# The maximum over the ffn channels as a running maximum of absolute values in spent conv rows

### What is the reference?

```python
def act_quant(x):
    scale = 127.0 / jnp.clip(jnp.max(jnp.abs(x), axis=-1, keepdims=True), 1e-05)
    return jnp.clip(jnp.round(x * scale), -128, 127) / scale

h = bit_linear(x, w1)                       # 256 -> 1024 channels, input through act_quant
h = depthwise_conv1d(h.transpose(0, 2, 1), conv_w, conv_b)   # 3 taps along the sequence
h = jax.nn.silu(h.transpose(0, 2, 1))
return bit_linear(h, w2)                    # act_quant(h) needs max |h| over the 1024 channels
...
x = _layernorm(x + _L0_ffn_ref(x, ...))
```

### What was edited?

The two reductions and the closing maximum per batch are gone. ScalarE writes |hid| of chunk m over the row `gconv[m % 4]`, which is spent once the SiLU has been read from it; its order is now evacuate chunk m, SiLU of chunk m - 1, absolute value of chunk m - 2. VectorE keeps a running maximum of these rows in `colmax[:, 0]`, seven elementwise maxima per batch, each behind the taps of a later chunk and the last two behind all taps. From chunk 4 on, an evacuation waits for the maximum that read its row, where it waited for the SiLU before. All four order tables are replaced; their digits are cut below.

```diff
--- before.py
+++ after.py
@@ -86,7 +86,8 @@
     "xhi": 2,
     "gmid": KM,
     "hid": KM,
-    "colmax": 1,
+    "habs": KM,
+    "rmax": KM - 1,
     "scale": 1,
     "scaled": len(POOL_SCALES),
     "hq": KM,
@@ -100,25 +101,26 @@
 
 MERGE = {
     "pe":
...
 }
 
 
@@ -700,7 +702,7 @@
                     yield
 
                 p = take("amax")
-                side.wait("colmax", 1)
+                side.wait("rmax", KM - 1)
                 for t in range(NT):
                     last = pe.transpose(p[:, t * P:(t + 1) * P], colmax[s][:, 0, t * P:(t + 1) * P], ident)
                 fill("amax", last)
@@ -924,17 +926,21 @@
 
                 yield from upper_parts("x3", "xhi", False)
                 act.wait_ge(taps_ready, 2)
-                for m in range(KM + 1):
+                for m in range(KM + 2):
                     if m < KM:
                         p = side.full(f"g.{m}")
                         if m >= 4:
-                            side.wait("hid", m - 3)
+                            side.wait("rmax", max(m - 4, 1))
                         done(act.activation(gconv[s][:, m % 4, :], p[:], ACT.Identity,
                                             bias=fc[:, m, TAPS_F:TAPS_F + 1], scale=fcs[:, m, 1:2]), "gmid", s)
                         yield
-                    if m >= 1:
+                    if 1 <= m <= KM:
                         side.read(f"g.{m - 1}")
                         done(act.activation(hid[s][:, m - 1, :], gconv[s][:, (m - 1) % 4, :], ACT.Silu), "hid", s)
+                        yield
+                    if m >= 2:
+                        side.wait("hid", m - 1)
+                        done(act.activation(gconv[s][:, (m - 2) % 4, :], hid[s][:, m - 2, :], ACT.Abs), "habs", s)
                         yield
                 p = side.full("scale")
                 read_by(s, "scale", act.activation(colmax[s][:, 1, :], p[:], ACT.Copy))
@@ -1390,6 +1396,16 @@
                     yield
                 yield from rest_of_x(3, "xhi")
                 vec.wait_ge(taps_ready, 2)
+                top = colmax[s][:, 0, :]
+
+                def row_maximum(m):
+                    side.wait("habs", m + 1)
+                    if m > 1:
+                        side.wait("rmax", m - 1)
+                    done(vec.tensor_tensor(top, gconv[s][:, 0, :] if m == 1 else top, gconv[s][:, m % 4, :], ALU.max),
+                         "rmax", s)
+                    yield
+
                 for m in range(KM):
                     g = side.psum(f"g.{m}")
                     c = gconv[s][:, m % 4, :]
@@ -1401,16 +1417,10 @@
                     read_by(s, f"g.{m}", vec.scalar_tensor_tensor(c[:, 0:S - 1], g[:, 1:S], fcs[:, m, 2:3],
                                                                   c[:, 0:S - 1], ALU.mult, ALU.add))
                     yield
-                    if m % 4 == 3:
-                        side.wait("hid", m + 1)
-                        n = st(vec.tensor_reduce(colmax[s][:, m // 4, :],
-                                                 hid[s][:, m - 3:m + 1, :].rearrange("p m t -> p t m"),
-                                                 AX, ALU.max, apply_absolute_value=True))
-                        yield
-                wt(n)
-                done(vec.tensor_tensor(colmax[s][:, 0, :], colmax[s][:, 0, :], colmax[s][:, 1, :], ALU.max),
-                     "colmax", s)
-                yield
+                    if m >= 3:
+                        yield from row_maximum(m - 2)
+                for m in (KM - 2, KM - 1):
+                    yield from row_maximum(m)
                 p = side.full("amax")
                 read_by(s, "amax", vec.tensor_reduce(amax2[s][:, 0, :], p[:].rearrange("p (t h) -> p t h", t=NT),
                                                      AX, ALU.max))
```

More of the change, by code:

```diff
@@ L102 @@
     "pe":
[L103 to L106, removed]
+        "100010011101101000001111111111111001001111110000100111011000111100010101010100011100110000000001"
@@ L107 @@
+        "010011111100110000101000011001101111000000100001101000010011011010011011101010100101110111001111"
+        "010011111010010111000011001001101101111101011100000010011111100110000010000000110101011111100000"
+        "10001000111111110000001111000010111101011111111010111110011111011110111001001111",
     "act":
-        "010001010000011011110100000001100011011110010010000110001001101111101111111111011000001110110100"
-        "010000000000000000100110011100101100010011001110110111001110010110101001000011001010001100111100"
@@ L110 @@
-        "011001001011001100110000110001110111010010110101101111111100011000111111011100100100010110101000"
-        "00100000000010010011111110001110111111001011111010111111101110110001101111101111110001111",
-    "dve":
[L113 to L118, removed]
+        "000101010010010011111010100001010111110100010100000000000001011001000001111011111101111100010011"
@@ new lines @@
+        "110111110011001101000010000000000101001111001001101111110000101100101101011100010001110100100010"
+        "101000010111101111100010110110010110011001100100000110011001100010000000011011111111110111000001"
+        "111011101011011011101000010101000100000010000111110001111111110111000101111100111111110110111110"
+        "0111001101011011000101111",
+    "dve":
+        "000100000111110001110000111111111101000001010110100000111100111100001011010011011010001100100000"
+        "000011110100100100100010011000000110101111111110111101010100100010010111010111111111111110001000"
+        "001100011111010100011100011000111111001111100000110001110110001000010001010000000000011000000110"
+        "101011101000010011010011110111010000000001101100110101000100110111111011101111010100001010001110"
+        "011111111111111111001010100100000111111111110100001100011111111111011111011100000000000000000000"
+        "0000000000000000000000111111111111111111111111111111111111111111",
@@ L119 @@
     "pool":
-        "000000110000100000010111011111111110111010000010000000010001110000111111111111111111000000000000"
-        "0000000000111100111111110001011101001011111001000000000000111111111111111111111100001111000111",
+        "000000111100000000101101111111101011001100001001000000000011100001111111111111111111000000000000"
+        "0000111100001000101111111111000111011100000001000100000001011111111111111111111100001111000111",
 }
```

### What does the profiler show before the change?

One profiled execution on the slowest core, in us unless ns is written; L12 is line 12 of the kernel. 1 busy time (PEld: TensorE's weight loads), 2 busy tenths in 40 slices (PEclk: granted clock), 3 DMA queues, 4 the chain that ended last, 5 costly groups with the idle time before them and its releaser, 6 DMA issues.

```text
span 480.0 us, 5912 instructions
## 1 busy us (share of the span) xinstructions
PE 399.5 (83%) x2048; PEld 311.5 (65%) x2048; DVE 346.2 (72%) x590; ACT 251.5 (52%) x510; POOL 182.6 (38%) x211
## 2 busy tenths in 40 slices
PE   3558997955968789999999998588797789999994
PEld 3436886743746576787777776366585656886683
DVE  2499969898999986472478468998599896654530
ACT  4322437344354347477852688502766535765647
POOL 4601446125353843253150342434734414730103
PEclk9969999877789789999999999795899899999998
DMA  5994100010000000000100001000000000000002
GB/s 144 253 261 126 45 0 1 2 44 1 1 0 0 1 0 1 1 2 0 43 2 1 0 2 44 0 2 1 1 0 0 0 3 1 0 1 0 1 0 89
DMA packets 17372, 12.90 MB, mean 27 GB/s; under 512 B 6759, under 2 KB 16320, under 8 KB 17344
## 3 DMA queue, kind: packets, MB, share of 16 engines
q1 hardware_dynamic: 16880, 12.32, 8.4%
q10 hardware_dynamic: 144, 0.20, 0.8%
q0 software_dynamic: 320, 0.02, 0.0%
HBM read 10.23 MB, written 2.10 MB: 26 GB/s over the span
## 4 chain that ended last, share of the span: by engine, by line
PE 46%; DVE 34%; ACT 9%; issue 4%; DMA 2%; POOL 2%; SPq 1%; POOLq 0%; ACTq 0%; DVEq 0%
PE bank L640 7%; PE bank L605 7%; PE bank L621 6%; PE bank L767 4%; PE bank L749 4%; PE bank L587 4%; DVE arena L1429 3%; PE bank L671 3%; DVE arena L1432 3%; DVE pad L1397 3%; DVE colmax L1406 3%; DVE arena L1458 3%; DVE arena L1353 3%; PE bank L738 2%; DVE pad L1401 2%
## 5 line engine op out<-in xcount | busy, mean ns | idle before, releaser
L1023 POOL TENSOR_TENSOR rstd<-vareps,halfneg 128x2 f32<-128x2 f32 x48 | 33.7, 703 | 159.5 <-ACT xn L847 78.4
L1471 DVE TENSOR_REDUCE smax<-bank 128x8 f32<-128x512 f32 x32 | 22.0, 687 | 37.0 <-PE bank L749 36.7
L621 PE MATMUL bank<-W_out_sb,arena 128*128 128x256 f32 x128 | 35.3, 432 | 6.9 <-ACT arena L960 6.9
L621 PEld LDWEIGHTS bank<-W_out_sb,arena 128*128 128x128 f32 x128 | 26.9, 217 | 13.2 <-ACT arena L960 6.9
L749 PE MATMUL bank<-kbd,arena 128*128 128x512 f32 x64 | 34.4, 619 | 0.1
L1458 DVE SCALAR_TENSOR_TENSOR arena<-pad,acs,arena 128x512 f32<-128x512 f32 x32 | 30.4, 953 | 5.6 <-POOL arena L1106 5.3
L587 PE MATMUL bank<-eye_sb,xn 128*128 128x128 f32 x128 | 22.0, 302 | 12.9 <-POOL xn L1031 9.7
L767 PEld LDWEIGHTS bank<-vbd,arena 128*128 128x128 f32 x256 | 31.3, 192 | 1.6 <-DVE arena L1485 1.2
L767 PE MATMUL bank<-vbd,arena 128*128 128x34 f32 x256 | 31.6, 270 | 0.5 <-DVE arena L1485 0.3
L1406 DVE TENSOR_REDUCE colmax<-arena 128x512 f32<-128x2048 f32 x8 | 30.1, 3766 | 2.4 <-ACT arena L937 2.2
L932 ACT ACTIVATE pad<-bank,fc,fcs 128x512 f32<-128x512 f32 x32 | 24.6, 771 | 12.5 <-PE bank L697 12.3
(11 more groups left out here) (206 smaller groups left out, 1082.6 us busy)
## 6 DMA issues: line engine op xcount, KB each, us to landing
xin<-in_x_dram SPq DMA_DIRECT2D x4, 512.0 KB, 3.8
arena<-in_L_ffn_w_dram SPq DMA_DIRECT2D x2, 1024.0 KB, 7.4
out_dram<-arena SPq DMA_DIRECT2D x8, 256.0 KB, 2.2
pad<-in_L_attn_W_in_dram SPq DMA_DIRECT2D x2, 512.0 KB, 8.1
arena<-in_L_attn_w_in_dram SPq DMA_DIRECT2D x2, 256.0 KB, 4.5
arena<-in_L_xattn_W_dram SPq DMA_DIRECT2D x1, 512.0 KB, 3.9
W_out_sb<-in_L_attn_W_out_dram SPq DMA_DIRECT2D x1, 512.0 KB, 5.7
arena<-in_dft_dram SPq DMA_DIRECT2D x2, 256.0 KB, 5.4
```

The costliest lines, as they stand in the source:

```text
L621: last = pe.matmul(p[tt // 2][:, tt % 2 * D:(tt % 2 + 1) * D], lhs[:, k, tt * P:(tt + 1) * P], weights[:, k, :], start=row is None and k = ...
L1023: done(pool.tensor_tensor(rstd[s][:, 2 * h:2 * h + 2], vareps[s][:, 2 * h:2 * h + 2], halfneg[:, 0:2], ALU.pow), "rstd", s)
```

### How fast was the old version?

| what | before |
|---|---|
| time, median of 3 runs (lowest to highest) | 482.82 us (482.21 to 483.62) |
| profiled execution, its own time | 481.83 us |
| its span in the trace | 480.0 us |
| TensorE matmul busy | 399.5 us (83%) |
| VectorE busy | 346.2 us (72%), 590 instructions |
| ScalarE busy | 251.5 us (52%), 510 instructions |
| GpSimd busy | 182.6 us (38%) |
| chain of waits, by engine | TensorE 46%, VectorE 34%, ScalarE 9% |

### What did the forecast say?

VectorE was taken to set the pace around the feed-forward layer: 2.6 us saved in each of three batches, 7.8 us, less 1.9 us for three absolute values in the tails, leaves 5.9 us, giving 477.0 us, range 469.0 to 485.0.

### Did it help?

Slower: a run takes 0.51% more time than it did.

The changed kernel takes 484.70 us (median of 6 runs, 483.92 to 486.51) against 482.67 us before (6 runs, 481.73 to 483.62). The ratio is 1.0051 with a 95% interval of 1.0034 to 1.0068: half a per cent slower, where 477.0 us was forecast.

The account below looks back on a forecast made before the run.

Parts of the forecast that it names:

- The size of a maximum: VectorE, feed-forward layer: each of 28 elementwise maxima of 128x512 takes 0.8 us, 5.6 us per batch.
- the sum over the chain: VectorE's maximum over the ffn channels: 2.6 us less per batch, counted for three batches, 7.8 us.
- The tail: After the last SiLU: one absolute value and one maximum replace a 3.8 us reduction and a 0.68 us maximum; scale sooner.
- ScalarE has the room: ScalarE, feed-forward layer: room for 32 absolute values of 0.63 us, 20 us in all; 1.9 us charged in tails.
- The order tables, left unpriced: New order tables touch every stage, can't be priced from rows; no size given, they widen the range.
- The way to the other side, 487 us: GpSimd slows maxima to 1.170 us, longer conv-row hold costs some 1 us per batch: 487 us; chance of slower 0.20.

### Why was the prediction wrong?

The forecast was 477.0 us, faster; the kernel took 484.7 us against 482.7, slower by 0.5%. The main cause has two parts. First, what VectorE saved bought nothing: with the absolute values and the hold on the conv rows (an evacuation waits until a maximum has read its row) both taken out of the changed kernel, VectorE had 12.7 us less to do than before and the kernel took 482.0 us against 482.1 (ratio 0.9991, 0.9964 to 1.0019). Second, those two additions then made the kernel slower: with them it took 484.7 us, ratio 1.0051 (1.0034 to 1.0068), 2.7 us more than without.

1. **The size of a maximum was right.** The prediction took 0.8 us, between 0.684 us undisturbed and 1.170 us beside GpSimd; the 28 maxima averaged 0.793 us, from 0.675 to 1.787 us. VectorE's busy time fell by 12.4 us. The Trainium skill, "SBUF — State Buffer", section "Who interferes with whom", says that a VectorE instruction with two SBUF inputs contends with a GpSimd instruction that reads SBUF, and that a reduction on this chip does not. The trace agrees on the first: the slowest maximum, 1.787 us, ran beside such an instruction. It agrees on the second but for some 0.2 us: the eight reductions before lay between 3.665 and 3.917 us, the two longest beside GpSimd. That the average came so near to 0.8 us is in part luck, since 0.8 was a choice between two rows.

```profile
157.61 1.61 POOL L1112 TENSOR_TENSOR arena<-arena 128x512 f32<-128x512 f32 x1
...
157.99 1.79 DVE L1405 TENSOR_TENSOR colmax<-colmax,pad 128x512 f32<-128x512 f32 x1
```

2. **The step that failed is the sum over the chain.** Because three reductions stood whole in the chain of waits, 2.6 us per batch were counted in full for three batches, 7.8 us. The chain did not bear that count: two of the three reductions belong to the second batch and one to the fourth, and the third batch has none in the chain, so two batches would have given 5.2 us. Nor did such a saving arrive: the maximum's share of the chain fell from 13.8 to 9.4 us, and it came into the two batches that had had none. With each reduction in the kernel before shortened in place and nothing added, VectorE lost 18.7 us of work and the kernel came down by 4.8 to 6.4 us, about 0.3 of it; the granted clock rose too, from 0.926 to 0.939, and what it gave is in that share. With the seven maxima in the order of before, but no absolute values and no hold, VectorE had 12.8 us less and the kernel took 484.65 us, ratio 1.0056 (1.0034 to 1.0079). The chain names the engine that was late; just behind it stood other waits. In that run VectorE's four waits for the upper parts from ScalarE and for three TensorE results rose from 12.3 to 30.5 us (that execution was 2.9 us slower than the median, so up to so much may be its own), and its last feed-forward stage took 33.6 us, where it had taken 33.5, with VectorE 3.9 us less busy. In the changed kernel VectorE's idle time rose from 133.8 to 148.7 us.

3. **The tail did not get shorter, and the changed kernel's path did not run through its end.** The prediction had a 3.8 us reduction and a maximum of 0.68 us replaced by one absolute value and one maximum after the last SiLU. In the last batch it was 4.9 us from the last SiLU's end to the last maximum's end before, and 4.7 us after. Behind the last taps VectorE first does 3.25 us of the other slot's taps and then three maxima, not one (2.28 us), and the last two absolute values stand in ScalarE's order behind SiLUs of the other slot that wait for VectorE. The chain of the changed kernel leaves this tail for 3.7 us of TensorE's products for the other slot and the residual sum behind them, which starts 0.8 us after the last maximum has ended, so an earlier end of the maxima alone would not have brought the scale forward there.

4. **"ScalarE has the room" was not enough.** The sum charged the absolute values with 1.9 us and the hold with nothing; together they cost some 2.7 us. ScalarE has idle time in sum, but its instructions start in a fixed order, and the conv rows became a shared resource. Leaving out the absolute values alone gave 483.4 us, and giving them rows of their own 483.7 us; the intervals of both ratios overlap the changed kernel's, and only both left out together, at 482.0 us, is clear of it, so the 2.7 us are not divided between them. In the order of before the hold shows large: 496.1 us with it and 486.95 without. With it the evacuations there waited 9.9 us for maxima to give rows back.

5. **The order tables, left unpriced, have no price apart from the work.** They fix in which order each engine serves the two slots. With the old work in the new tables the kernel took 498.7 us, with the new work in the old tables 499.8 us, against 482.4 and 484.7 for the matched pairs. A table serves the work it goes with. Of the 17.4 us that the new work loses in the old order, 3.6 go with the place of the last two maxima and 9.2 with the hold. Of the rest, taking out the absolute values gave 2.3 us, with overlapping intervals, and 2.6 us remain with no added ScalarE work at all. (The four come to 17.7 us, since the times of before that they were compared with differ by up to 0.5 us.)

6. **The way to the other side, 487 us, was half right.** GpSimd slowed single maxima, but not their average to 1.170 us. The longer hold on the conv rows did make the evacuations wait, 4.2 us in two waits of the changed kernel.

What stays open: the new order begins the first batch's feed-forward stage 17.8 us later than the old one and makes most of it good by the last batch. No run mixed the two orders, so it isn't shown what part of the lost gain goes with that start: the equal times without the two additions may hide a gain from the maxima and a price of the order. The clock has a part that no run separates either. The ten executions of that kernel went from 480.4 us at a mean granted clock of 0.951 to 486.7 at 0.923, most lay at 0.944, and the changed kernel's six lay at 0.933 to 0.940.

### What carries over to other kernels?

A long instruction in the chain of waits is worth its length only up to the next wait behind it; shorten it in place and measure the share that arrives (here about 0.3, what the clock gave included) before building a replacement that moves work to another engine. When engines walk fixed orders, price an addition at its place in the order: behind what does it stand, and which buffer does it hold longer. New work and a new order belong to one change, so a cross of both (old work in the new order, new work in the old) shows interaction, and only leaving out single costs inside one order shows their price.

### What did the runs show of the hardware?

A reduction of VectorE over four chunks per result took 3.766 us for 2048 elements per partition, 1.84 ns each, and over two chunks 1.244 us for 1024, 1.21 ns each: half the elements took a third of the time. In the trace of the kernel before, a sum over 1024 elements lying in a row (four results) took 1.209 us and one over 2048 in a row (one result) 2.28 us, so the two-chunk form runs at the pace of a plain row and the four-chunk form does not. Why, no run here shows.
